# A two-layer graph attention kernel: which steps turn their mask by DMA, in what portions, and where four residual blocks are read from

### Which function is being tuned?

```python
def layer0(x, feat, adj, W, b, w1, b1, w2, b2):      # inlayer = x, inlayer2 = feat
    h = feat @ W.T + b
    logits = (h @ w1 + b1)[:, None] + (h @ w2 + b2)[None, :]
    bias_mat = -1e9 * (1.0 - (adj > 0))
    return softmax(leaky_relu(logits, 0.01) + bias_mat, axis=-1) @ x

def layer1(x, adj, W, a):
    h = x @ W
    e = leaky_relu((h @ a[:128, 0])[:, None] + (h @ a[128:, 0])[None, :], 0.2)
    att = softmax(where(adj > 0, e, -1e12), axis=1)
    return elu(att @ h)

x = layernorm(x + layer0(x, ...))
x = layernorm(x + layer1(x, ...))
```

### Which lines change?

Seven steps (8, 11, 14, 17, 20, 23, 26) in place of nine (7, 9, ... 23) have their mask turned by DMA. Both chunks of such a step go in one transfer of 512 KB, issued once both are masked. ScalarE makes the two masks right behind that of the last chunk in front that TensorE turns. Step 26 writes where x lies, and so waits until the residual of blocks 0 to 3 is taken. That residual is read from x in SBUF in place of a load of 256 KB for each block. The buffers to_turn move to another part of the same group, and x and the features change places in it. Cut to its core:

```diff
...
 
-    BY_DMA = (7, 9, 11, 13, 15, 17, 19, 21, 23)
+    BY_DMA = (8, 11, 14, 17, 20, 23, 26)
     TO_TURN = 4
...
 
-        feat = early(3)[:, 0:TILES * D].rearrange("p (t d) -> p t d", d=D)
-        x_in = early(3)[:, TILES * D:2 * TILES * D].rearrange("p (t d) -> p t d", d=D)
+        feat = early(3)[:, TILES * D:2 * TILES * D].rearrange("p (t d) -> p t d", d=D)
+        x_in = early(3)[:, 0:TILES * D].rearrange("p (t d) -> p t d", d=D)
         feat_t = early(2)[:, 0:3 * BLOCK]
...
 
-        to_turn = early(3)[:, 2 * GROUP:4 * GROUP].bitcast(f8).rearrange("p (b c) -> p b c", b=TO_TURN)
+        to_turn = early(3)[:, 6 * GROUP:8 * GROUP].bitcast(f8).rearrange("p (b c) -> p b c", b=TO_TURN)
 
...
         mask_turned = sem("mask_turned")
-        dma_turned = [sem(f"dma_turned{k}") for k in range(TO_TURN)]
+        dma_turned = [sem(f"dma_turned{k}") for k in range(TO_TURN // 2)]
         mask_stored = sem("mask_stored")
...
 
+        X_BLOCKS = 4
+
         TURNED = (0, 1)
...
 
+        def step_of_kind(step):
+            return of_kind(2 * step) // 2
+
         def mask_pairs(g, q, k):
...
 
-            def turn_by_dma(n):
-                step, u = divmod(n, 2)
+            def turn_by_dma(step):
                 g, q = divmod(step, BLOCKS)
-                at = of_kind(n)
-                sp.wait_ge(mask_made, 2 * n + 2)
-                sp.dma_start_transpose(mask_t[:, g, q, u * BLOCK:(u + 1) * BLOCK].bitcast(b16).rearrange("p (i r) -> p i r", r=P),
-                                        to_turn[:, at % TO_TURN, :].bitcast(b16)).then_inc(dma_turned[at % TO_TURN], 16)
+                at = of_kind(2 * step)
+                pair = to_turn[:, at % TO_TURN:at % TO_TURN + 2, :].rearrange("p b c -> p (b c)")
+                sp.wait_ge(mask_made, 4 * step + 4)
+                if g == GROUPS - 1:
+                    sp.wait_ge(filled_made, BLOCKS // 2)
+                sp.dma_start_transpose(mask_t[:, g, q, :].bitcast(b16).rearrange("p (i r) -> p i r", r=P),
+                                        pair.bitcast(b16)).then_inc(dma_turned[step_of_kind(step) % 2], 16)
 
...
                 load_chunk(n)
-                if by_dma(n - SLOTS):
-                    turn_by_dma(n - SLOTS)
+                if by_dma(n - SLOTS) and (n - SLOTS) % 2 == 1:
+                    turn_by_dma((n - SLOTS) // 2)
                 if n == 2:
...
                 pool.wait_ge(fill_made, e - BLOCKS + 3)
-                pool.wait_ge(resid_loaded[e % 2], 16 * (e // 2 + 1))
+                pool.wait_ge(resid_loaded[e % 2], 16 * ((e - X_BLOCKS) // 2 + 1))
                 tiles = flat(rows[e % 2][:, :, :])
...
                     if at >= TO_TURN:
-                        act.wait_ge(dma_turned[at % TO_TURN], 16 * (at // TO_TURN))
+                        act.wait_ge(dma_turned[at // 2 % 2], 16 * (at // TO_TURN))
                     pairs = to_turn[:, at % TO_TURN, :].rearrange("p (s i e) -> p s i e", s=2, e=2)
...
                 if n == 2 * (GROUPS - 1) * BLOCKS:
-                    for b in range(TO_TURN):
-                        act.wait_ge(dma_turned[b], 16 * (2 * len(BY_DMA) // TO_TURN + (b < 2 * len(BY_DMA) % TO_TURN)))
+                    act.wait_ge(filled_made, BLOCKS // 2)
+                if n == 2 * STEPS - 4:
+                    for b in range(2):
+                        act.wait_ge(dma_turned[b], 16 * ((len(BY_DMA) + 1 - b) // 2))
                 A.activation(mask_t[:, g, q, u * BLOCK:(u + 1) * BLOCK], turned[at % 2][:, :], ACT.Copy).then_inc(mask_stored, 1)
...
             def load_resid(e):
-                if e >= 2:
-                    act.wait_ge(normed_stored[e % 2], 16 * (e // 2))
-                    act.wait_ge(scores_made, 2 * (e - 1))
-                    act.wait_ge(sum_added, K * (e - 1))
+                act.wait_ge(normed_stored[e % 2], 16 * (e // 2))
+                act.wait_ge(scores_made, 2 * (e - 1))
+                act.wait_ge(sum_added, K * (e - 1))
                 act.dma_start(flat(rows[e % 2][:, :, :]), x_v[e]).then_inc(resid_loaded[e % 2], 16)
...
 
+            def make_next(n):
+
+                by_tensor = [m for m in range(CHUNKS) if not by_dma(m)]
+                at = of_kind(n) + 2
+                if at < len(by_tensor):
+                    m = by_tensor[at]
+                    make_mask(m)
+                    while m + 1 < CHUNKS and by_dma(m + 1):
+                        m += 1
+                        make_mask(m)
+
             store_mask(2)
...
                     store_mask(n)
-                if n + 2 < CHUNKS:
-                    make_mask(n + 2)
+                    make_next(n)
                 g, at = divmod(n, 2 * BLOCKS)
...
                     load_r(1)
-                if n in (15, 16):
-                    load_resid(n - 15)
                 if g >= 2 and at == 2:
...
                         make_factors(2 * g - 2)
-                        load_resid(2 * g)
+                        if 2 * g >= X_BLOCKS:
+                            load_resid(2 * g)
                     if at == 15:
                         make_factors(2 * g - 1)
-                        load_resid(2 * g + 1)
+                        if 2 * g >= X_BLOCKS:
+                            load_resid(2 * g + 1)
             for b in range(BLOCKS - 2):
...
                 if layer == 0 and k == 0:
-                    for m in (2 * (g * BLOCKS + q), 2 * (g * BLOCKS + q) + 1):
-                        if pairs:
-                            dve.wait_ge(dma_turned[of_kind(m) % TO_TURN], 16 * (of_kind(m) // TO_TURN + 1))
-                        else:
-                            dve.wait_ge(mask_stored, of_kind(m) + 1)
+                    step = g * BLOCKS + q
+                    if pairs:
+                        dve.wait_ge(dma_turned[step_of_kind(step) % 2], 16 * (step_of_kind(step) // 2 + 1))
+                    else:
+                        dve.wait_ge(mask_stored, of_kind(2 * step + 1) + 1)
                 if seg == GROUPS and k == 0:
...
                 V.tensor_scalar(empty[:, :], got[:, :, 0], 0.0, None, ALU.is_equal).then_inc(empty_made, 1)
-                dve.wait_ge(resid_loaded[e % 2], 16 * (e // 2 + 1))
+                if e < X_BLOCKS:
+                    resid = x_in[:, K * e:K * e + K, :]
+                    if e < 2:
+                        dve.wait_ge(x_block_loaded[e], 16)
+                    else:
+                        dve.wait_ge(x_loaded[0], 16)
+                        dve.wait_ge(normed_stored[e % 2], 16 * (e // 2))
+                        dve.wait_ge(sum_added, K * (e - 1))
+                        dve.wait_ge(scores_made, 2 * (e - 1))
+                else:
+                    resid = tiles
+                    dve.wait_ge(resid_loaded[e % 2], 16 * ((e - X_BLOCKS) // 2 + 1))
                 dve.wait_ge(mean_ready, 1)
...
                 for s in range(K):
-                    ins = V.scalar_tensor_tensor(tiles[:, s, :], mean_row[:, :], empty[:, s:s + 1], tiles[:, s, :],
+                    ins = V.scalar_tensor_tensor(tiles[:, s, :], mean_row[:, :], empty[:, s:s + 1], resid[:, s, :],
                                                  ALU.mult, ALU.add)
```

### What does the profiler show before the change?

How to read it: one execution, slowest core, us unless ns; L and a number is a source line. 1 busy time by engine, 2 the same in 40 slices (tenths; PEclk the granted TensorE clock), 3 DMA queues, 4 the chain that set the end, 5 groups by cost and what they waited for, 6 DMA issues and landing times.

```text
span 509.0 us, 4843 instructions
## 1 busy us (share of the span) xinstructions
PE 488.1 (96%) x1375; PEld 233.1 (46%) x1375; DVE 428.9 (84%) x870; ACT 232.5 (46%) x414; POOL 135.9 (27%) x107
## 2 busy tenths in 40 slices
PE   7899999999999899999999999999999999999991
PEld 4545544444444344454444444444444444444440
DVE  5799788989777997699977999899979999699434
ACT  3878756686666666657762321023102201013132
POOL 1199994123001420013202442013101130021111
PEclk9999999999999899999999999999999999999996
DMA  8999999999999989988530010101020001001100
GB/s 307 387 385 387 369 303 330 340 336 342 345 346 282 376 260 339 329 296 284 193 124 3 0 41 0 43 0 41 21 63 0 21 23 41 0 1 42 41 21 21
DMA packets 63144, 90.14 MB, mean 177 GB/s; under 512 B 22089, under 2 KB 22670, under 8 KB 63118
## 3 DMA queue, kind: packets, MB, share of 16 engines
q1 hardware_dynamic: 58672, 81.47, 49.5%
q10 hardware_dynamic: 4446, 8.36, 5.1%
HBM read 80.87 MB, written 4.23 MB: 167 GB/s over the span
## 4 chain that ended last, share of the span: by engine, by line
PE 80%; DMA 8%; DVE 6%; ACT 2%; issue 1%; SPq 1%; POOL 0%; POOLq 0%; DVEq 0%; ACTq 0%
PE acc L1276 74%; DMA mask_t<-mask_t 5%; PE turned L1193 3%; DVE weights L937 3%; DMA adj_in<-in_adj_dram 2%; DMA mask_t<-in_x_dram 2%; ACT mask_t L577 1%; PE misc L1307 1%; PE acc L1258 1%; DVE weights L941 1%; SPq L406 1%; PE misc L1295 1%; SPq L364 0%; DVE rows L972 0%; DVE rows L964 0%
## 5 line engine op out<-in xcount | busy, mean ns | idle before, releaser
L1276 PE MATMUL acc<-weights,values 128*128 128x512 f32 x736 | 330.2, 596 | 4.7 <-DVE weights L937 3.8
L1276 PEld LDWEIGHTS acc<-weights,values 128*128 128x128 f32 x736 | 135.3, 191 | 157.0 <-issue 145.1
L941 DVE SCALAR_TENSOR_TENSOR weights<-r_rows,factor_t,mask_t 128x1024 f32<-128x1024 f32 x136 | 176.2, 1328 | 20.5 <-PE acc L1276 17.1
L1276 PE MATMUL acc<-mask_t,values 128*128 128x512 f32 x272 | 119.0, 592 | 0.0
L583 ACT ACTIVATE mask<-adj_in 128x1024 fp8e4<-128x1024 int32 x92 | 92.4, 1048 | 7.7 <-DMA adj_in<-in_adj_dram 6.2
L1276 PEld LDWEIGHTS acc<-mask_t,values 128*128 128x128 f32 x272 | 51.4, 190 | 63.1 <-issue 59.1
L937 DVE SCALAR_TENSOR_TENSOR weights<-r_rows,factor_t,mask_t 128x1024 f32<-128x1024 f32 x48 | 63.7, 1371 | 17.2 <-DMA mask_t<-mask_t 12.9
L493 POOL TENSOR_TENSOR rstd<-variance,half_neg 128x4 f32<-128x4 f32 x16 | 28.7, 1791 | 168.2 <-DVE variance L1014 143.7
L941 DVE SCALAR_TENSOR_TENSOR mask_t<-r_rows,factor_t,mask_t 128x1024 f32<-128x1024 f32 x44 | 57.2, 1343 | 2.2 <-PE acc L1276 2.2
L599 ACT ACTIVATE mask_t<-turned 128x512 f32<-128x512 f32 x46 | 27.4, 595 | 67.7 <-PE turned L1193 66.1
L671 ACT ACTIVATE adj_in<-adj_in,shift_n,rstd 128x128 f32<-128x128 f32 x28 | 11.5, 482 | 74.3 <-DVE shift_n L1018 74.3
(11 more groups left out here) (164 smaller groups left out, 246.3 us busy)
## 6 DMA issues: line engine op xcount, KB each, us to landing
adj_in<-in_adj_dram SPq DMA_DIRECT2D x128, 512.0 KB, 7.0
mask_t<-in_L_gnn_inlayer_dram SPq DMA_DIRECT2D x8, 256.0 KB, 4.7
r_rows<-r_dram ACTq DMA_DIRECT2D x4, 512.0 KB, 7.9
rows<-in_x_dram ACTq DMA_DIRECT2D x8, 256.0 KB, 6.3
x_dram<-rows ACTq DMA_DIRECT2D x8, 256.0 KB, 4.7
adj_in<-x_dram SPq DMA_DIRECT2D x8, 256.0 KB, 2.7
out_dram<-adj_in ACTq DMA_DIRECT2D x7, 256.0 KB, 2.0
mask_t<-in_x_dram SPq DMA_DIRECT2D x3, 512.0 KB, 8.3
```

What stands on the lines that cost most here:

```text
L941: V.scalar_tensor_tensor(place_of(n), r_rows[:, seg % 2, :], factor_t[layer][:, jt:jt + 1], mask_bytes(g, q, k, 0, GROUP), ALU.max, ALU.mu ...
L1276: ins = mm(acc[seg % 2][b][:, :], values[:, jt, :], place_of(n)[:, b * BLOCK:(b + 1) * BLOCK], start=jt == 0, stop=jt == TILES - 1)
```

### What were the times without the change?

| | before |
|---|---|
| time, median of 3 | 509.41 us (508.23 to 515.5) |
| the profiled execution's own time | 511.0 us |
| its span | 509.0 us |
| granted TensorE clock, mean | 0.989 |
| busy TensorE (PE) | 488.1 us (96%) |
| busy VectorE (DVE) | 428.9 us (84%) |
| busy ScalarE (ACT) | 232.5 us (46%) |
| busy GpSimd (POOL) | 135.9 us (27%) |
| chain that ended last | PE 80%, DMA 8%, DVE 6%, ACT 2% |
| adj read by | about 245 us; DMA engines 8 to 9 tenths busy until then |

### What was predicted before the run?

The prediction took TensorE to bound the kernel. From 509.4 us it added 1.7 us for turns moved to TensorE and took off 2.8 us of stalls, giving 508.3 us, range 504.5 to 513.

### What happened to the run time?

Run time went up by 1.4%.

The changed kernel takes 519.19 us (median of 6, 515.47 to 520.76) where the kernel before takes 512.03 us (median of 6, 508.23 to 515.5; three of them are those of the 509.41 us above): the ratio is 1.0136, with a 95% interval of 1.0078 to 1.0195. It is slower by about 7 us, where no change was forecast, and lies outside the stated range of 504.5 to 513. Taken by 2%, that counts as the same; it is clear of the noise. All ratios leave out the few executions that lie more than 1.5% above the fastest of their kernel, so that they differ a little from the quotient of two medians.

The account below looks back on a forecast made before the run.

Parts of the forecast that it names:

- The first step: TensorE bounds the kernel; in steps 7 to 23 it idles 3.84 us behind DMA-turned masks, of which 2.8 us go.
- Four chunks more turned on TensorE: Two DMA steps fewer move four chunks to TensorE, each shifting later products by 0.43 us: 1.7 us added.
- ScalarE's part: The copies and masks on ScalarE that go with the moved chunks lie off the path that sets the end.
- The doubled transfer: Both chunks of a DMA step, turned in one transfer, land in about 11 us; the earlier start pays for it.
- The way named for a slower end: Pairs land later than single chunks; seven steps hold TensorE 17.2 us, ending at 524.5 us; slower by over 2%: 0.04.
- The four loads of residual less: The residual of four blocks costs no load: 4 x 256 KB less while the DMA engines are full.
- The base: The time of the kernel before that the forecast sum starts from: 509.4 us.

### Why was the prediction wrong?

The main cause of the loss: ScalarE now makes three chunks' masks in a row, about 6 us, ahead of keeping an accumulator (copying it out, so that TensorE can turn it) or normalising a block, which TensorE and VectorE wait for. In the changed kernel's trace TensorE stands still 7.95 us for it: 3.03 and 1.86 us ahead of turning a kept accumulator, and 1.38 and 1.68 us for weights that VectorE could not make, because rstd, a factor of the next block's normalising, came late. The 1.86 us are the delay that a row of three left behind, not one that stands right ahead of that keep. With only the keep and the normalising put ahead of the masks, everything else of the change kept, the idle fell to 0.22 us and the ratio to before from 1.0136 to 0.9972; with the old order of the masks it was 0.9971; with the keep alone put ahead, 1.0016.

Point by point:

- The first step: TensorE bounds the kernel, and at most 3.84 us of its idle, behind masks turned by DMA, can be given back; 2.8 us were forecast to go. The idle went, all of it in the changed kernel's trace. The bound was too low, as the idle took TensorE's clock along: in the kernel before, the granted clock was 0.66 from 174 to 178 us, right behind the idle of 2.46 us. The 16 products there took 8.83 us, where 16 at 110.96 us took 7.13 us, so 1.7 us more could be won.
- Four chunks more turned on TensorE were to add 1.7 us. The traces agree: each turn shifts the products behind it by 0.43 to 0.44 us (105.34 to 105.78 us in the changed kernel), and 16 transposes were added.
- ScalarE's part was put at nothing: its copies and masks were said to lie off the path that sets the end, and making both masks of a DMA step earlier was counted only as a gain. This is the step that failed. The amount of ScalarE's work hardly changed (232.5 us busy before, 233.0 after, 45% of the span), but its order did. The prediction followed the new order only for when a mask is ready to be turned, and did not ask what else stands in ScalarE's queue behind it. That cost 7.95 us of TensorE's idle in the changed kernel's trace. The Trainium skill, PSUM — Partial Sum Buffer, section "Engine vs sequencer instructions", says that the queues of ScalarE, VectorE and GpSimd are strict FIFO (first in, first out). By that rule the keep cannot pass a mask that stands ahead of it; the trace agrees, with the keep at 89.60 us, right behind the third chunk's mask, and so does VectorE, which stood 4.1 us at the one small instruction that needs rstd and made no weights behind it.
- Whether the choice of steps has a part in it stays open. In the kernel before, the first keep came at 84.09 us; there step 9 was turned by DMA, and no mask turned by TensorE had to be stored in its place. But with the nine steps of before and the new order of masks, a row of three, stretched by waits for loads, still ended only at 91.58 us, right ahead of that keep, and the kernel took 523.61 us. With the old order and the new steps it took 509.83 us, so the new steps do no harm without the new order.
- The doubled transfer was to land in about 11 us, and the earlier start to pay for it. It landed in 9.7 us, against 7.8 for a single one before, and VectorE's waits for it fell from 12.9 to 2.2 us. With each chunk in a transfer of its own the kernel took 1.014 times before (1.006 to 1.022), against 1.0136, and the four idle stretches stayed.
- The way named for a slower end, a pair that lands late, did not happen in the changed kernel: no idle of TensorE stands behind a mask turned by DMA. The slower end came about by another way.
- The four loads of residual less bought nothing that a run shows by itself. That part was not tried alone.
- The base was low: the forecast of 508.3 us starts from 509.4 us, the median of three executions, and that of six is 512.03 us. These are 2.6 of the 10.9 us between forecast and measurement.

The sum, from the two profiled executions: idle 7.95 - 3.84 = +4.1, clock -1.7, turns +1.7, together 4.1 of the 4.7 us between the spans. The same sum holds for the kernel with the keep and the normalising put ahead: idle 0.22 - 3.84 = -3.6, clock -1.7, turns +1.7, and its first full steps began 2.0 us later (28.88 us against 26.88), together -1.6 us; its span was 507.5 us against 509.0.

The medians stand some 2 us farther apart than the profiled executions. The clock can be a part of that: in the profiled execution of the changed kernel the idle of 3.03 us cost no clock, while with single transfers an idle of 3.04 us at the same place was followed by a granted clock of 0.57 for 4 us. The work from there to the next turned accumulator took 7.48 us (90.57 to 98.05 us) in place of 6.08 us (90.24 to 96.32 us), 1.4 us more, and the span was 515.2 us, not 513.7. But the clock is not all of it. Of the changed kernel's executions, those with a mean granted clock of 0.986 and 0.987 took 518.94 to 520.76 us, yet the one with the highest, 0.995, took 517.76 us, 2.3 us more than the profiled one at 0.992. What made up that rest is open.

### What carries over to other kernels?

When work is moved within an engine's queue, list what now stands behind it and who waits for that: an engine busy less than half of the time (here 45%) can still hold up the busiest one by some microseconds if a long row of uncritical work stands ahead of a short critical item. Put the short item that others wait for (here a copy of 0.6 us and a normalising of 1.6 us) ahead of the row; moved so, the kernel took 0.9972 times before, and nothing was lost by it. And read ScalarE's, VectorE's and GpSimd's timelines around each point where engines hand over, such as a segment's end, rather than their busy shares.

### What did the runs show of the hardware?

Idle of nearly the same length cost TensorE's clock in some executions and not in others. The granted clock, with the engine's idle just before (kernel before; the changed kernel; single transfers; the nine steps of before, in this order; columns: stretch, its length, busy us of PE, PEld, DVE, ACT and POOL, clock, DMA share, GB/s):

```profile
174.00:178.00 4.00, 4.00 (x7) 1.58 (x6) 4.00 (x9) 1.98 (x3) 3.77 (x5) 0.66 1.10 373
```

```profile
90.00:94.00 4.00, 3.76 (x12) 1.98 (x13) 1.28 (x1) 3.05 (x5) 0.00 (x0) 1.00 1.06 390
```

```profile
90.00:94.00 4.00, 3.43 (x8) 2.10 (x9) 0.00 (x0) 3.38 (x6) 0.00 (x0) 0.57 1.09 281
```

```profile
126.00:130.00 4.00, 3.55 (x4) 1.40 (x5) 3.96 (x19) 0.00 (x0) 1.90 (x3) 0.50 1.10 335
```

The idles ahead of them were 2.46, 3.03, 3.04 and 6.07 us. TensorE's clock has two levels here, 1.2 and 2.4 GHz. It was at 1.2 GHz for the whole of the fourth stretch (0.50), for parts of the first and third, and stayed at 2.4 GHz in the second. Three more idles left the granted clock at 1.00: 2.30 us in the kernel with the old order of masks, and 2.43 and 2.88 us in that with the nine steps of before. So an idle of some 2 to 3 us cost its own length alone in four cases, and 1.4 and 1.7 us more in two; what decides it, these traces do not show. A part of the spread between executions of one kernel (5.3 us over the six of the changed one) may come from that.
